# Column-half loads for chunks 0, 29 and 30, and a finer last piece, in a dropout-matmul-layernorm kernel

**Trace summary.** The page is one execution under the profiler, slowest core; times in us unless marked ns, Lnnn a source line. Parts: engine busy times, 40 slices in busy tenths (PEclk is TensorE's granted clock), DMA queues, the critical chain, the costliest instruction groups (busy, mean ns, idle before and its releaser), DMA issues.

```text
span 696.0 us, 35739 instructions
## 1 busy us (share of the span) xinstructions
PE 583.9 (84%) x17024; PEld 425.1 (61%) x17024; DVE 595.3 (86%) x430; ACT 175.7 (25%) x351; POOL 52.0 (7%) x73
## 2 busy tenths in 40 slices
PE   1087898998799898998899988998989989889895
PEld 0046566675567575676666756675666756657674
DVE  0477988899889988899888998899898998889993
ACT  2021223222132221321233211322223212322120
POOL 5200000003000110002000030001100020000301
PEclk9999999999899998999999999999899989989998
DMA  8999999999999999999999999999999999999770
GB/s 304 388 392 415 423 422 420 422 413 413 423 422 422 421 421 422 420 418 422 421 422 422 413 416 422 422 422 422 421 421 422 420 421 422 421 419 388 300 264 17
DMA packets 40449, 277.04 MB, mean 398 GB/s; under 512 B 1584, under 2 KB 3888, under 8 KB 8688
## 3 DMA queue, kind: packets, MB, share of 16 engines
q1 hardware_dynamic: 38128, 269.62, 94.1%
q0 software_dynamic: 2160, 7.08, 2.6%
q10 hardware_dynamic: 144, 0.13, 0.1%
HBM read 274.73 MB, written 2.10 MB: 398 GB/s over the span
## 4 chain that ended last, share of the span: by engine, by line
DMA 41%; PE 32%; DVE 17%; issue 8%; SPq 0%; ACT 0%; DVEq 0%; POOLq 0%; POOL 0%
DMA adj_in<-adj 41%; PE acc L334 27%; DVE adj_t L236 16%; PE spread L326 4%; PE spread L356 2%; DVE stats L256 1%; DVE mean_var L261 0%; ACT x_in L200 0%; DVEq L233 0%; POOLq L64 0%; POOL rstd L422 0%; SPq L140 0%; SPq L139 0%; DVE x_in L305 0%; SPq L160 0%
## 5 line engine op out<-in xcount | busy, mean ns | idle before, releaser
L236 DVE STREAM_TRANSPOSE adj_t<-adj_in 128x2048 f32<-128x2048 f32 x252 | 560.8, 2283 | 80.6 <-PE acc L334 43.0
L334 PE MATMUL acc<-adj_t,x_rep 32*64 32x256 f32 x16384 | 503.7, 396 | 97.5 <-DVE adj_t L236 85.9
L334 PEld LDWEIGHTS acc<-adj_t,x_rep 32*64 32x64 f32 x16384 | 390.0, 139 | 228.9 <-issue 146.0
L189 ACT ACTIVATE x_rep<-spread 128x512 f32<-128x512 f32 x256 | 132.2, 602 | 461.2 <-PE spread L326 461.2
L326 PE MATMUL spread<-x_next,sel 32*128 32x512 f32 x512 | 73.9, 647 | 7.2 <-ACT x_next L181 7.2
L422 POOL TENSOR_TENSOR rstd<-var_eps,neg_half 128x4 f32<-128x4 f32 x16 | 16.3, 1026 | 572.7 <-DVE var_eps L266 572.7
L181 ACT ACTIVATE x_next<-x_drop 128x512 f32<-128x512 f32 x64 | 41.8, 653 | 0.0
L326 PEld LDWEIGHTS spread<-x_next,sel 32*128 32x128 f32 x512 | 20.2, 184 | 31.4 <-issue 31.4
L200 ACT ACTIVATE x_in<-acc 128x256 f32<-128x256 f32 x28 | 8.5, 389 | 35.5 <-PE acc L334 35.5
L356 PEld LDWEIGHTS spread<-fold,x_in 128*128 128x128 f32 x128 | 14.9, 191 | 4.1 <-issue 2.7
L356 PE MATMUL spread<-fold,x_in 128*128 128x64 f32 x128 | 16.0, 278 | 1.0 <-DVE x_in L305 1.0
(11 more groups left out here) (16 smaller groups left out, 14.3 us busy)
## 6 DMA issues: line engine op xcount, KB each, us to landing
adj_in<-adj SPq DMA_DIRECT2D x62, 4096.0 KB, 17.1
adj_in<-adj SPq DMA_DIRECT2D x4, 2048.0 KB, 12.5
h<-x POOLq DMA_DIRECT2D x8, 256.0 KB, 6.7
out<-h POOLq DMA_DIRECT2D x7, 256.0 KB, 6.5
x_in<-x POOLq DMA_DIRECT2D x6, 256.0 KB, 11.1
x_drop<-u POOLq DMA_DIRECT2D x6, 256.0 KB, 13.5
x_in<-x SPq DMA_DIRECT2D x2, 256.0 KB, 3.3
x_drop<-u SPq DMA_DIRECT2D x2, 256.0 KB, 4.4
```

What stands on the lines that cost most here:

```text
L189: last = nc.scalar.activation(x_rep[:, s % STEPS, q, :], spread[q][:, :], COPY)
L236: nc.vector.transpose(dst[:, i], src[:, q // E, q % E]).then_inc(turned[q], 1)
L334: return nc.tensor.matmul(acc[r][half * D:(half + 1) * D, 0:COLS], x_rep[part, step, kq, col:col + D], moving[part], start=start, stop=stop)
```

**Timings so far.**

| | before |
|---|---|
| median of 3 runs | 697.4 us (696.62 to 697.41) |
| the profiled execution's own time | 697.92 us |
| its span | 696.0 us |
| TensorE matmul (PE) busy | 583.9 us, 84% |
| VectorE (DVE) busy | 595.3 us, 86% |
| moved by DMA | 277.04 MB, mean 398 GB/s |
| 4 MB loads of `adj`, issue to landing | 62, median 17.1 us |
| one turn of 128x2048 elements | 2283 ns |

**Reference program.**

```python
keep = (u >= 0.1).astype(x.dtype)
x_drop = x * keep / (1.0 - 0.1)
y = x + jnp.matmul(adj, x_drop)
m = jnp.mean(y, axis=-1, keepdims=True)
v = jnp.var(y, axis=-1, keepdims=True)
out = (y - m) / jnp.sqrt(v + 1e-05)
```

**Patch.** Chunks 0, 29 and 30 are loaded in four pieces of 2 MB instead of two of 4 MB: both row halves of the first 1024 columns, then both of the second, each with a semaphore of its own. Their eight turns go in the order of these pieces. The last chunk's second 1024 columns come in three pieces of 512, 256 and 256 columns, and the products of the last quarter follow in two steps. The rest of the chunks, the ring and the arithmetic stay.

```diff
@@ -47,7 +47,9 @@
     TURNS = Q * HALVES
     LC = CHUNKS - 1
     HB = BLOCKS // 2
-    HC = KS // 2
+    PIECED = (0, LC - 2, LC - 1)
+
+    LAST_PIECES = ((2, 0, HB), (3, 0, HB // 2), (3, HB // 2, HB))
     assert COLS == 256 and PIECE == 512 and SPAN == 512 and BLOCKS == 4 * Q and RH == 4 and STEPS * E == Q
 
 
@@ -91,7 +93,8 @@
         agg = spread[0:2]
 
         adj_loaded = [sem(f"adj_loaded{i}") for i in range(RING)]
-        last_loaded = [sem(f"last_loaded{i}") for i in range(4)]
+        piece_loaded = {n: [sem(f"piece_loaded{n}_{i}") for i in range(STEPS * HALVES)] for n in PIECED}
+        last_loaded = [sem(f"last_loaded{i}") for i in range(HALVES + len(LAST_PIECES))]
         x_loaded = [sem(f"x_loaded{i}") for i in range(PIECES)]
         h_loaded = sem("h_loaded")
         x_dropped = sem("x_dropped")
@@ -118,7 +121,14 @@
 
         TURN_ORDER = ((0, 0), (1, 0), (2, 0), (0, 1), (3, 0), (1, 1), (2, 1), (3, 1))
 
-        LAST_ORDER = ((0, 0), (1, 0), (0, 1), (1, 1), (2, 0), (2, 1), (3, 0), (3, 1))
+        PIECE_ORDER = ((0, 0), (1, 0), (0, 1), (1, 1), (2, 0), (3, 0), (2, 1), (3, 1))
+
+        def whole_loads(m):
+
+            return sum(1 for k in range(m % RING, m + 1, RING) if k // HALVES not in PIECED)
+
+        def piece_cols(q, lo, hi):
+            return slice(KS + ((q - 2) * HB + lo) * B * E, KS + ((q - 2) * HB + hi) * B * E)
 
         def slot(m):
 
@@ -148,12 +158,26 @@
                     n, i = divmod(m - RING, HALVES)
                     sp.wait_ge(turned[Q - 1], n * HALVES + i + 1)
 
+            def load_piece(n, a, i):
+                g, c = divmod(n, C)
+                cols = slice(a * KS, (a + 1) * KS)
+                sp.dma_start(adj_in[:, slot_rows(n * HALVES + i), cols],
+                             adj_v[g, :, i * RH:(i + 1) * RH, c * KC + a * KS:c * KC + (a + 1) * KS]
+                             ).then_inc(piece_loaded[n][a * HALVES + i], 16)
+
             load_x(sp, 0)
             load_x(sp, 1)
             for g in range(G):
                 for c in range(C):
                     if g * C + c == LC:
                         break
+                    if g * C + c in PIECED:
+                        for a in range(STEPS):
+                            for i in range(HALVES):
+                                if a == 0:
+                                    wait_free((g * C + c) * HALVES + i)
+                                load_piece(g * C + c, a, i)
+                        continue
                     for i in range(HALVES):
                         m = (g * C + c) * HALVES + i
                         wait_free(m)
@@ -166,9 +190,9 @@
                 sp.dma_start(adj_in[:, slot_rows(m), 0:KS],
                              adj_v[G - 1, :, i * RH:(i + 1) * RH, k:k + KS]).then_inc(last_loaded[i], 16)
             rows = slice(slot(LC * HALVES) * RH, (slot(LC * HALVES) + HALVES) * RH)
-            for i in range(2):
-                cols = slice(KS + i * HC, KS + (i + 1) * HC)
-                sp.dma_start(adj_in[:, rows, cols], adj_v[G - 1, :, :, k + KS + i * HC:k + KS + (i + 1) * HC]).then_inc(last_loaded[2 + i], 16)
+            for j, (q, lo, hi) in enumerate(LAST_PIECES):
+                cols = piece_cols(q, lo, hi)
+                sp.dma_start(adj_in[:, rows, cols], adj_v[G - 1, :, :, k + cols.start:k + cols.stop]).then_inc(last_loaded[HALVES + j], 16)
             store_last(sp, 1)
 
         @block.scalar
@@ -210,7 +234,7 @@
                 if g < G - 1:
                     copy_sums(g)
             act.wait_ge(agg_ready, 2 * (G - 1))
-            act.wait_ge(quarter_used, G * C * Q)
+            act.wait_ge(quarter_used, G * C * Q - HALVES + len(LAST_PIECES))
             for q in range(2):
                 nc.scalar.activation(sums_of(q), acc[q][:, 0:COLS].rearrange("f (n r) -> f n r", r=B), COPY).then_inc(sums_copied, 1)
             store_last(act, 0)
@@ -227,23 +251,25 @@
                 m = n * HALVES + i
                 if n == LC:
                     dve.wait_ge(last_loaded[i], 16)
+                elif n in PIECED:
+                    dve.wait_ge(piece_loaded[n][q // E * HALVES + i], 16)
                 else:
-                    dve.wait_ge(adj_loaded[slot(m)], ((m - (slot(m) - 1) % RING) // RING + 1) * 16)
+                    dve.wait_ge(adj_loaded[slot(m)], whole_loads(m) * 16)
                 if n > 0:
                     dve.wait_ge(quarter_used, (n - 1) * Q + q + 1)
                 src = adj_in[:, slot_rows(m), :].rearrange("p n (b k s e) -> p b e n k s", b=STEPS, s=B, e=E)
                 dst = adj_t[:, q, :].rearrange("p (k i n r) -> p i n k r", k=BLOCKS, i=HALVES, n=RH, r=B)
                 nc.vector.transpose(dst[:, i], src[:, q // E, q % E]).then_inc(turned[q], 1)
 
-            def turn_last(q, e):
-
-                dve.wait_ge(last_loaded[q], 16)
+            def turn_last(j):
+                q, lo, hi = LAST_PIECES[j]
+                dve.wait_ge(last_loaded[HALVES + j], 16)
                 dve.wait_ge(quarter_used, (LC - 1) * Q + q + 1)
                 first = slot(LC * HALVES) * RH
-                cols = slice(KS + (q - 2) * HC, KS + (q - 1) * HC)
-                src = adj_in[:, first:first + TILES, cols].rearrange("p n (k s e) -> p e n k s", s=B, e=E)
+                src = adj_in[:, first:first + TILES, piece_cols(q, lo, hi)].rearrange("p n (k s e) -> p e n k s", s=B, e=E)
                 dst = adj_t[:, q, :].rearrange("p (e k n r) -> p e n k r", e=E, k=HB, n=TILES, r=B)
-                nc.vector.transpose(dst[:, e], src[:, e]).then_inc(turned[q], 1)
+                for e in range(E):
+                    nc.vector.transpose(dst[:, e, :, lo:hi], src[:, e]).then_inc(turned[q], 1)
 
             def add_residual(g, b):
                 dve.wait_ge(agg_ready, 2 * g + b + 1)
@@ -267,7 +293,7 @@
 
             def chunk(g, c):
                 n = g * C + c
-                for turn_no, (q, i) in enumerate(TURN_ORDER):
+                for turn_no, (q, i) in enumerate(PIECE_ORDER if n in PIECED else TURN_ORDER):
                     if turn_no == 3:
                         for s in range(STEPS):
                             if n + 1 < C:
@@ -293,13 +319,12 @@
                 for c in range(C):
                     if g * C + c < LC:
                         chunk(g, c)
-            for q, i in LAST_ORDER:
-                if q < 2:
-                    turn(LC, q, i)
-                else:
-                    turn_last(q, i)
-
-            dve.wait_ge(quarter_used, G * C * Q)
+            for q, i in PIECE_ORDER[0:4]:
+                turn(LC, q, i)
+            for j in range(len(LAST_PIECES)):
+                turn_last(j)
+
+            dve.wait_ge(quarter_used, G * C * Q - HALVES + len(LAST_PIECES))
             for q in range(2, Q):
                 dst = sums[:, :].rearrange("f (n q r) -> f q n r", q=Q, r=B)[:, q]
                 nc.vector.tensor_copy(dst, acc[q][:, 0:COLS].rearrange("f (n r) -> f n r", r=B)).then_inc(sums_added, 1)
@@ -340,14 +365,16 @@
                         last = product(q // E, k, q % E, r, adj_t[:, q, k * COLS:(k + 1) * COLS], start, stop)
                 return last
 
-            def contract_last(q):
+            def contract_last(j):
+                q, lo, hi = LAST_PIECES[j]
+                before = sum(1 for piece in LAST_PIECES[:j] if piece[0] == q) * E
                 for e in range(E):
-                    pe.wait_ge(turned[q], LC * HALVES + e + 1)
-                    for k in range(HB):
+                    pe.wait_ge(turned[q], LC * HALVES + before + e + 1)
+                    for k in range(lo, hi):
                         for r in range(Q):
-                            j = e * HB + k
-                            last = product(STEPS - 1, (q - 2) * HB + k, e, r, adj_t[:, q, j * COLS:(j + 1) * COLS],
-                                           False, q == Q - 1 and j >= BLOCKS - 2)
+                            at = e * HB + k
+                            last = product(STEPS - 1, (q - 2) * HB + k, e, r, adj_t[:, q, at * COLS:(at + 1) * COLS],
+                                           False, j == len(LAST_PIECES) - 1 and e == E - 1 and k >= hi - 2)
                 last.then_inc(quarter_used, 1)
 
             def fold_group(b):
@@ -404,8 +431,8 @@
             pe.wait_ge(turned[1], CHUNKS * HALVES)
             products(1, range(BLOCKS)).then_inc(quarter_used, 1)
             pe.wait_ge(x_rep_ready[1], CHUNKS * 2)
-            contract_last(2)
-            contract_last(3)
+            for j in range(len(LAST_PIECES)):
+                contract_last(j)
             pe.wait_ge(sums_copied, G * Q + 2)
             pe.wait_ge(sums_added, 2)
             fold_group(0)
```

**Estimate beforehand.** The prediction took the kernel to be bound by its loads through most of the run, with TensorE's start on chunk 30 setting the end. Sum: 697.4 - 3.2 - 0.5 = 693.7 us, range 690.8 to 697.2 us.

**Effect.** Change in run time: -0.2%.

| | before | changed |
|---|---|---|
| median of 20 runs | 697.28 us (696.18 to 699.54) | 695.93 us (694.06 to 697.86) |
| the profiled execution's own time | 697.92 us | 696.88 us |
| its span | 696.0 us | 694.9 us |

The ratio is 0.998, 95% interval 0.9972 to 0.9989: 1.35 us faster by the medians, where 3.7 us were forecast (697.4 to 693.7 us). The time lies inside the forecast range.

What follows compares the result with a forecast made beforehand.

Steps and rivals of the forecast that it cites:

- TensorE's wait of 3.2 us ahead of chunk 30 goes, because the turn it needs moves from fourth to third place.: Chunks 29 and 30: turn (0,1) comes third instead of fourth, so all of TensorE's 3.2 us wait should go.
- From 651.94 us TensorE is busy nearly without a gap, so that start sets the end.: End of the run: TensorE is busy from 651.94 us until its products end at 686.7 us, so chunk 30's start decides.
- The last load must keep up, and there is room for a late one.: Last chunk: a start 3.2 us sooner still leaves 1.6 us; engines only 0.61 busy from 650 to 660 us.
- the way to a slower kernel of 699.5 us: Load stream: queue order and later-freed slot run it dry twice for some 2 us, narrower rows load slowly; slower 0.08.
- Column halves for the first chunk gain 0.5 us.: Start-up: TensorE begins after 4 MB, some ten microseconds sooner; slots come free earlier, allowed 0.5 us of gain.
- the start is bound by bytes: Start-up, 20 to 52 us: DMA engines already full at 388 and 396 GB/s; the same bytes must still come through.
- Cutting the last piece in two leaves more margin.: Last chunk's final load: cutting its last piece in two leaves more than the 1.6 us that remain.

**Why the prediction had the sign right and the size wrong.**

**The main cause of the small gain.** The three kernels without the fault described here were 1.9 to 2.7 us faster than the kernel before on their chip; the change loses 1.5 to 2.0 us of that to a hole in the stream of loads, which its order of issue makes. Chunks 29 and 30 are loaded as first columns of slot A, first columns of slot B, second columns of A, second columns of B. SyncE issues in that order, so the second columns of A, which have room, stand behind B's wait: at chunk 29 one piece was issued at 599.49 us and the other three at 613.76 us. There the loads fall to 83 GB/s for 612 to 616 us (395 GB/s in the kernel before), the last chunk's second row half lands at 665.1 us, and TensorE waits 1.76 us for its turn. With only the order of issue altered, so that both pieces of A go first, the same stretch ran at 411 GB/s, that wait was 0.28 us and the kernel took 694.91 us against 696.83 us for the change on the same chip. With chunk 0 left whole the same alteration took the kernel from 696.39 to 694.94 us. At chunk 30 the order makes a smaller dip of the same kind, which the alteration also filled in the first of these pairs (347 to 411 GB/s over 630 to 640 us) but not in the second (385 to 376), where the time fell all the same; so the hole at chunk 29 is the one that counts most, though no run altered it alone. The Trainium skill, "DMA: Bandwidth & Descriptors", section "Queues, rings and completion order", says that the descriptors of SyncE's queue are consumed in ring order on each DMA engine; the traces agree as far as they go: VectorE's waits for the last chunk's loads end in the order of their issue, at 665.09, 670.53 and 677.45 us. The wait that cost time lay one step ahead, in SyncE's own program.

**"TensorE's wait of 3.2 us ahead of chunk 30 goes, because the turn it needs moves from fourth to third place."** Right: the wait fell from 3.21 us to a stand of 0.16 us, and the start moved from 651.94 to 649.10 us.

**The size of that term.** The sum took the wait alone, 3.2 us, and so was too small here. After the wait of 3.21 us TensorE ran in part at half clock (1.2 instead of 2.4 GHz; the granted clock of 650 to 660 us was 0.83) and the first quarter took 5.40 us; without the wait it took 3.71 us. The term was worth 4.5 us in the trace, not 3.2 us. The Trainium skill, "TensorE: Matmul & The Clock Gate", section "Part 1: The HAM clock gate (the "warmup" mystery)", says that an array left idle falls to 1.2 GHz, and this trace agrees (granted clock 0.83 in that stretch, 1.00 without the wait). Not every such stand had this price: in the same trace, behind a stand of 3.26 us at 163.44 us, a quarter took 3.71 us.

**"From 651.94 us TensorE is busy nearly without a gap, so that start sets the end."** This held for the kernel before and not for the changed one. Chunk 30 starts 2.84 us sooner, but the products end only 1.10 us sooner (685.62 us against 686.72 us): TensorE now waits 1.76 us ahead of the last chunk and stands 1.18 us inside its second quarter, where it stood 0.06 us before. The hole explains the wait, not the stand. Without the hole, and with all else of the change, the gain was 1.9 us by the medians and 2.3 us by the ratio, not 3.7.

**"The last load must keep up, and there is room for a late one."** This is the step that failed: the sum put the price of a late load at nothing, and it was 1.5 to 2.0 us of the time. The check was made on the last load of all, which ended at 673.6 us, and on the idle share at 650 to 660 us (0.61). But the load that came late was an earlier one, the last chunk's second row half, and the room at 650 to 660 us was what the hole at 612 us used up: in the changed kernel the engines are full there, at 411 GB/s. The hole was named, with the order of issue as its reason, but only as the way to a slower kernel of 699.5 us, and left out of the sum. Its cost is not all or nothing: it took away more than half of the gain, and the kernel still came out 1.35 us faster in one measurement and level with the kernel before in another (696.83 against 696.78 us).

**"Column halves for the first chunk gain 0.5 us."** Not borne out. With the first chunk's change alone the kernel took 697.45 us against 697.60 us for the kernel before on the same chip, ratio 1.0004 (0.9991 to 1.0018). TensorE starts some 9 us earlier and waits 8.59 us ahead of chunk 1, because the second row half of chunk 1 is there to be turned no sooner than before (60.56 us, 60.65 us before). That the start is bound by bytes was right; the allowance beside it had no row of its own. A later theory, that the start costs 1.1 us through TensorE's half clock behind that wait, found no support either: with the change at the end alone the kernel had ratio 0.9989 of the kernel before, and with the whole change 0.998 and 0.9989.

**"Cutting the last piece in two leaves more margin."** It had no effect: with the last 1024 columns in two pieces instead of three, and both columns of a slot issued first, the kernel took 0.9965 of the time of the kernel before, against 0.9961 and 0.9967 in the two kernels with that order and three pieces. TensorE is behind its turns by then.

**What stays open.** Inside the last chunk's second quarter TensorE stands 1.18 us in the changed kernel and 0.06 us in the kernel before, with no wait that the profile's chain shows. It stood 0.79 us with the two wider last pieces, so the narrow ones are not what makes it, or not alone. The traces point at something else: a 16 KB load of instructions (queue q8 of the DMA rows, kind "instruction") ends at 672.40 us in the changed kernel, and TensorE goes on 1.60 us later, at 674.00 us. In all six traces with a stand at that place, the 0.06 us included, it goes on 1.46 to 1.60 us after the end of such a load; in the two without one (the end changed alone, and the first chunk alone) TensorE comes to that place 1.5 us after it, so no sooner either. So TensorE may wait there for its own instructions; no run altered this, and it is not shown. The medians of the same kernel also differ between measurements (695.93 and 696.83 us for the change), so differences in microseconds are taken between kernels timed on one chip, and only ratios to the kernel before are compared across chips.

**What to carry to other kernels.**

When a load is cut into pieces that go to several ring slots, issue every piece of a slot that is free before any piece that has to wait for another slot; a queue that issues in order lets one wait hold back all that is behind it. When a wait on the critical path is removed, check each load that follows against the new times, not the last one alone, and take idle share late in the stream as room only if nothing earlier uses it up. A wait ahead of TensorE can be worth more than its length, though it is not always: read the duration of the first products behind it, too. And when TensorE comes to a place sooner, something else may hold it there, so count the gain at the end of the products and not at the start.

**What the runs showed of the hardware that was not expected.**

TensorE's clock fell after quite short stands, but the length of a stand did not decide it. A quarter of 128 matmul instructions took 3.71 us at the full clock. Behind stands of 2.26 and 3.21 us in the kernel before it took 5.40 us, in part at half clock, and behind a stand of 3.26 us in the same trace 3.71 us:

```profile
163.44 3.71 PE L334 MATMUL acc<-adj_t,x_rep 32*64 32x256 f32 x128 [3.26 <-DVE adj_t L236]
...
509.25 5.40 PE L334 MATMUL acc<-adj_t,x_rep 32*64 32x256 f32 x128 [2.26 <-DVE adj_t L236]
```

The kernel with the change at the end alone lost as much at the last chunk, behind a stand of 2.45 us; the changed kernel, behind 1.76 us at the same place, did not:

```profile
668.43 5.40 PE L359 MATMUL acc<-adj_t,x_rep 32*64 32x256 f32 x128 [2.45 <-DVE adj_t L262]
```

The loads ran at about 422 GB/s in the middle of the kernel with rows of 8 KB, at 411 GB/s at 650 to 660 us with rows of 4 KB, and at 351 GB/s at 672 to 674 us, where the rows of 1 KB of the two narrow last pieces pass (in the change's second trace). The rows are not all that differs between these stretches, and no run varied them alone.
